# Two steps to a PSUM bank, and a block's share of attention over two turns of 16 steps

### Which function is being tuned?

```python
xn = _layernorm(x, axis=-1)                                   # x: 6250 x 256, 100000 edges sorted by dst
x = x + gnn(xn, edge_index) + mix(xn)                          # two GCN layers; linear attention, 8 heads
x = x + ffn(_layernorm(x, axis=-1))                            # 8 experts, the best 2 of each row
# one GCN layer:
out = segment_sum((x @ W)[src] * norm[:, None], dst) + b; h = elu(out)
# linear attention:
q = elu(q) + 1; k = elu(k) + 1                                 # q, k, v are projections of xn
context = einsum('bhnd,bhne->bhde', k, v)
attn = einsum('bhnd,bhde->bhne', q, context) / max(q . sum(k), 1e-6)
out = attn @ Wproj.T + bproj
```

### Which lines change?

Two steps share a PSUM bank, so eight results fit in the same four banks. TensorE waits for adds only ahead of an even step, and VectorE's add of an even step waits for both products of the pair. The selecting matrices are made 10 steps ahead, with 16 slots. A block's share of the attention now starts in its own turn and ends in the next; the hand-overs inside it are 4 to 8 steps apart, and the last block's end follows the last step.

```diff
-ROWS, SELS, FOUR = 32, 12, 4
+ROWS, SELS, FOUR = 32, 16, 4
-AHEAD = 6
 PSB = 4
+SUMS = 2 * PSB
+AHEAD = SUMS + 2
         def step_bank(s):
-            return step_ps[s % PSB][:, 0:D]
+            return step_ps[s // 2 % PSB][:, s % 2 * D:(s % 2 + 1) * D]
         def step_add(v, layer, s, block):
-            if s > 0:
-                v.wait_ge(sem(f"added{layer}"), s)
             to = acc[:, bass.ds(block, D)]
-            v.tensor_tensor(to, to, step_bank(s), ALU.add).wait_op(sem(f"summed{layer}"), s + 1, "sem-ge"
-                                                                   ).then_inc(sem(f"added{layer}"), 1)
+            if s % 2 == 0:
+                if s > 0:
+                    v.wait_ge(sem(f"added{layer}"), s)
+                v.tensor_tensor(to, to, step_bank(s), ALU.add).wait_op(
+                    sem(f"summed{layer}"), min(s + 2, STEPS), "sem-ge").then_inc(sem(f"added{layer}"), 1)
+            else:
+                v.tensor_tensor(to, to, step_bank(s), ALU.add).wait_op(
+                    sem(f"added{layer}"), s, "sem-ge").then_inc(sem(f"added{layer}"), 1)
         def step_sum(t, layer, s, here):
-            if s < PSB:
+            if s < SUMS:
                 t.wait_ge(sem(f"selected{layer}"), s // FOUR + 1)
-            else:
-                t.wait_ge(sem(f"added{layer}"), s - PSB + 1)
+            elif s % 2 == 0:
+                t.wait_ge(sem(f"added{layer}"), s - SUMS + 2)
         def vector_steps(v, layer, between):
-            for s in range(0, 2 * FOUR, FOUR):
+            for s in range(0, AHEAD + 2, FOUR):
                 four_selects(v, layer, s)
...
# layer 0, vector: q and k of block i
-                        if k == 8:
+                        if k == 14:
# layer 0, tensor: projections of block i, then its context in the next turn
-                        if k == 3:
+                        if k == 8:
-                        if k == 13:
-                            ...
+                        if k == 5 and not is_first:
+                            context(i - 1)
                     tensor_steps(t, 0, between)
+                    context(NT - 1)
...
# layer 1, vector
-                        if k == 5:
+                        if k == 12:
                             v.wait_ge(sem("a_den"), i + 1)
-                        if k == 11:
+                        if k == TURN - 1:
                             v.wait_ge(sem("w_hi"), i + 1)
-                        if k == TURN - 2:
-                            ...
+                        if k == 10 and not is_first:
+                            finished(i - 1)
# layer 1, tensor
-                        if k == 3:
+                        if k == 7:
                             t.wait_ge(sem("a_qt"), i + 1)
-                        if k == 8:
-                            ...
-                        if k == 11:
-                            ...
+                        if k == 1 and not is_first:
+                            transposed(i - 1)
+                        if k == 7 and not is_first:
+                            mixed(i - 1)
                     tensor_steps(t, 1, between)
+                    transposed(NT - 1)
+                    mixed(NT - 1)
```

More of the change, by code:

```diff
@@ L64 @@
 DEN_MIN = 1e-6
-AHEAD = 6
 PSB = 4
-assert AHEAD >= PSB + 2 and SELS == 3 * FOUR and STEPS <= SG * P - FOUR
+SUMS = 2 * PSB
+AHEAD = SUMS + 2
+assert AHEAD % FOUR == 2 and SELS >= AHEAD + FOUR + 2 and SELS % FOUR == 0 and STEPS <= SG * P - FOUR
 def gps_layer(nc, x, src, dst, wqkv, wproj, bproj, gw1, gb1, gw2, gb2, wr, br, wide, vectors, out):
@@ L812, in _, with context @@
                     t.matmul(ps_k[:, 0:KC], zero[:, 0:P], zero[:, 0:KC], start=True, stop=False, skip_group_check=True)
+                    def context(i):
+                        t.wait_ge(sem("m_k"), i + 1)
+                        t.wait_ge(sem("m_v"), i + 1)
+                        for c in range(KC):
+                            t.matmul(ps_c[:, c * P:(c + 1) * P], vv[:, c * P:(c + 1) * P], qk[:, c * P:(c + 1) * P],
+                                     start=False, stop=False, skip_group_check=True)
+                            ins = t.matmul(ps_k[:, c:c + 1], qk[:, c * P:(c + 1) * P], valid[:, i:i + 1],
+                                           start=False, stop=False, skip_group_check=True)
+                        ins.then_inc(sem("m_kv"), 1)
                     def between(i, k):
@@ L1007, in _, with weights, load_x @@
                 def _(a):
-                    def loads(i, is_first):
-                        if not is_first:
+                    def weights(i):
+                        if i > 0:
+                            a.wait_ge(sem("w_lo"), i)
+                            for to, of in ((w_hi, whi), (w_lo, wlo)):
+                                a.dma_start(to[:, (i - 1) * SPLIT:i * SPLIT], of[:, :].bitcast(F32)).then_inc(sem("w_st"), 16)
+                        a.dma_start(wraw[:, :], wide[:, i * SPLIT:(i + 1) * SPLIT]).then_inc(sem("w_raw"), 16)
+                    def load_x(i):
+                        if i > 0:
                             a.wait_ge(sem("a_xadd"), i)
@@ L1015, in loads, with mixed @@
                             a.dma_start(xb[0:TAIL, :], x[i * P:N, :]).then_inc(sem("a_x"), 16)
[L1016 to L1035, removed]
+                    def mixed(i):
                         a.wait_ge(sem("a_t2"), i + 1)
@@ L1039, in one @@
                         a.wait_ge(sem("a_o"), i + 1)
-                        if not is_first:
+                        if i > 0:
                             a.wait_ge(sem("a_node"), i)
                         a.activation(mixb[:, :], ps_o[:, 0:D], ACT.Copy).then_inc(sem("a_mix"), 1)
+                    def one(i):
+                        if i > 0:
+                            a.wait_ge(sem("a_t"), i)
+                        a.activation(qc[:, :], tile(node, i), ACT.Copy).then_inc(sem("a_qc"), 1)
+                        weights(i)
+                        a.wait_ge(sem("a_t"), i + 1)
+                        a.activation(qt[:, :, :].rearrange("p c n -> p (c n)"), ps_t[:, 0:KC * P], ACT.Copy
+                                     ).then_inc(sem("a_qt"), 1)
+                        if i > 0:
+                            mixed(i - 1)
+                        a.wait_ge(sem("w_raw"), i * 16 + 16)
+                        if i > 0:
+                            a.wait_ge(sem("w_st"), i * 32)
+                        a.activation(whi[:, :], wraw[:, :], ACT.Copy).then_inc(sem("w_hi"), 1)
+                        load_x(i)
                     for i in range(NT):
-                        one(i, i == 0)
+                        one(i)
+                    mixed(NT - 1)
                     a.wait_ge(sem("w_lo"), NT)
@@ L1051, in _, with finished @@
                 def _(v):
+                    def finished(i):
+                        v.wait_ge(sem("a_x"), i * 16 + 16)
+                        v.wait_ge(sem("a_qd"), i + 1)
+                        v.wait_ge(sem("a_t"), i + 1)
+                        v.tensor_tensor(tile(node, i), xb[:, :], b_proj[:, :], ALU.add).then_inc(sem("a_xadd"), 1)
+                        v.wait_ge(sem("a_xadd"), i + 1)
+                        v.wait_ge(sem("a_mix"), i + 1)
+                        v.tensor_tensor(tile(node, i), tile(node, i), mixb[:, :], ALU.add).then_inc(sem("a_node"), 1)
                     def between(i, k):
                         is_first = i == 0
-                        if k == 0 and i == NT - 1:
-                            v.wait_ge(sem("a_xadd"), NT - 1)
-                            v.memset(xb[:, :], 0.0).then_inc(sem("a_xzero"), 1)
-                        if k == 5:
+                        if k == 12:
                             v.wait_ge(sem("a_den"), i + 1)
@@ L1068, in between @@
                                             ).then_inc(sem("a_qd"), 1)
-                        if k == 11:
+                        if k == 10 and not is_first:
+                            finished(i - 1)
+                            if i == NT - 1:
+                                v.wait_ge(sem("a_xadd"), NT - 1)
+                                v.memset(xb[:, :], 0.0).then_inc(sem("a_xzero"), 1)
+                        if k == TURN - 1:
                             v.wait_ge(sem("w_hi"), i + 1)
@@ L1072, in between, with transposed, mixed @@
                                             ).then_inc(sem("w_lo"), 1)
-                        if k == TURN - 2:
[L1074 to L1080, removed]
                     vector_steps(v, 1, between)
+                    finished(NT - 1)
                 @block.tensor
                 def _(t):
+                    def transposed(i):
+                        t.wait_ge(sem("a_qd"), i + 1)
+                        if i > 0:
+                            t.wait_ge(sem("a_qdt"), i)
+                        for c in range(KC):
+                            ins = t.transpose(ps_t2[:, c * P:(c + 1) * P], qd[:, c * P:(c + 1) * P], ident[:, :])
```

(8 more changed lines are left out.)

### What did one profiled run look like?

How to read it: one execution, slowest core, us unless ns; L and a number is a source line. 1 busy time by engine, 2 the same in 40 slices (tenths; PEclk the granted TensorE clock), 3 DMA queues, 4 the chain that set the end, 5 groups by cost and what they waited for, 6 DMA issues and landing times. The chain is left out here.

```text
span 3340.8 us, 45225 instructions
## 1 busy us (share of the span) xinstructions
PE 2365.7 (71%) x10847; PEld 1763.4 (53%) x10847; DVE 1748.7 (52%) x4268; ACT 620.9 (19%) x1318; POOL 1968.7 (59%) x2107
## 2 busy tenths in 40 slices
PE   3367766776666778356665566666669499999998
PEld 2144444444444446234443344444448399999997
DVE  6144444444444456244454445545556766676765
ACT  2000000000000005000010011011106444444443
POOL 1566666666666663666666666666643145555554
PEclk9677788788888879667777767777789599999999
DMA  6333333333333322444444445444431465555551
GB/s 160 120 92 90 90 89 90 90 89 89 88 90 90 90 82 78 117 138 141 139 145 135 140 144 146 139 143 147 143 102 56 153 204 148 145 147 150 148 148 20
DMA packets 177902, 397.25 MB, mean 119 GB/s; under 512 B 42393, under 2 KB 96570, under 8 KB 169514
## 3 DMA queue, kind: packets, MB, share of 16 engines
q0 software_dynamic: 96800, 233.29, 26.9%
q1 hardware_dynamic: 50926, 103.38, 8.7%
q10 hardware_dynamic: 30012, 58.67, 5.1%
HBM read 322.87 MB, written 75.01 MB: 119 GB/s over the span
## 5 line engine op out<-in xcount | busy, mean ns | idle before, releaser
L644 POOL DMA_INDIRECT rows<-rows_layer,srcs x1564 | 1539.8, 985 | 787.9 <-issue 385.4
L705 PE MATMUL l_bank<-rows,sel 128*128 x3332 | 1160.5, 479 | 639.0 <-issue 245.8
L695 DVE TENSOR_TENSOR acc<-acc,l_bank 128x256 f32 x1666 | 699.0, 420 | 1255.3 <-remote 578.5
L705 PEld LDWEIGHTS l_bank<-rows,sel 128*128 128x128 f32 x3332 | 696.9, 232 | 984.8 <-issue 463.4
L1638 PE MATMUL ps_y<-whl,hhi 128*128 128x512 f32 x896 | 320.8, 398 | 0.0
L1594 POOL DMA_INDIRECT out<-ys,g_sum x112 | 180.4, 1611 | 200.2 <-DVE ys L1550 174.1
L673 DVE TENSOR_TENSOR sel<-iota_n,dloc 128x512 f32<-128x512 f32 x418 | 286.5, 686 | 20.1 <-issue 20.1
L1509 ACT ACTIVATE hr<-ffn_bank,vec 128x256 f32<-128x256 f32 x448 | 213.1, 476 | 375.1 <-PE ffn_bank L1450 339.6
L1448 PE MATMUL ffn_bank<-xh,whl 128*128 128x256 f32 x896 | 252.2, 281 | 2.4 <-DVE xl L1524 2.4
L830 PE MATMUL l_bank<-w_qkv,xt 128*128 128x512 f32 (+1 forms) x392 | 194.6, 654 | 83.6 <-issue 55.4
L1449 PE MATMUL ffn_bank<-xl,whl 128*128 128x256 f32 x896 | 252.1, 281 | 0.0
(11 more groups left out here) (273 smaller groups left out, 2219.3 us busy)
## 6 DMA issues: line engine op xcount, KB each, us to landing
whl<-w_hi SPq DMA_DIRECT2D x32, 1024.0 KB
whl<-w_lo SPq DMA_DIRECT2D x32, 1024.0 KB
rows<-rows_layer,srcs POOLq DMA_INDIRECT x1564
w_qkv<-wide ACTq DMA_DIRECT2D x49, 335.0 KB
w_hi<-whi ACTq DMA_DIRECT2D x49, 335.0 KB
w_lo<-wlo ACTq DMA_DIRECT2D x49, 335.0 KB
rows_layer<-acc SPq DMA_DIRECT2D x25, 256.0 KB, 2.1
rows_x<-acc SPq DMA_DIRECT2D x7, 910.0 KB
```

The source lines that it names most:

```text
L644: pool.indirect_dma_start(rows[:, (n + 1) % ROWS, :], None, table[layer], bass.IndirectOffsetOnAxis(ap=srcs[:, n:n + 1], axis=0)).then_inc ...
L695: v.tensor_tensor(to, to, step_bank(s), ALU.add).wait_op(sem(f"summed{layer}"), s + 1, "sem-ge").then_inc(sem(f"added{layer}"), 1)
L705: t.matmul(step_bank(s), sel[:, s % SELS, :], rows_flat[:, bass.ds(slot * D, D)], start=True, stop=True).wait_op(sem(f"here{layer}"), t.to ...
```

### What were the times without the change?

| | before |
|---|---|
| median of 3 runs | 3350.73 us (3345.44 to 3353.94) |
| profiled execution | 3342.67 us |
| its span | 3340.8 us |
| PE busy | 2365.7 us (71%) |
| POOL busy | 1968.7 us (59%) |
| DVE busy | 1748.7 us (52%) |
| ACT busy | 620.9 us (19%) |

### What was expected?

The prediction took the message steps to hold back POOL's gathers, with POOL the next limit. About 60% of a 241 us ceiling, 145 us, off 3,350 us gave 3,205 us, range 3,095 to 3,320 us.

### Faster or slower?

The edit hardly moved the run time (-0.29%).

The change took the time from 3348.33 to 3337.55 us (medians of 16 and 15 runs): a ratio of 0.9971, 95% interval 0.9963 to 0.9979. That is 11 us where 145 had been forecast.

What follows compares the result with a forecast made beforehand.

Steps and rivals of the forecast that it cites:

- the steps hold POOL back: In both attention layers, gathers wait for message steps to free row buffers; POOL (busy 0.996 us of 1.471 per gather) limits next.
- TensorE's waits for VectorE's adds: In the attention layers' steps, 122.8 us of waiting, to be eased by eight steps of PSUM and half the semaphore waits.
- those ahead of the projection: TensorE's waits before the projection, 55.4 us, to be eased by putting 4 to 8 steps between the halves of a hand-over.
- 60% of GpSimd's 241 us ceiling: Both layers' buffer waits cut to 0.33 us each would save 241 us; about 60%, 145 us, was expected.
- 168 us that were counted as avoidable: For 1,091 gathers, 279 freed-buffer waits costing 260.3 us would lose 168 us if each took 0.33 us.
- The sign: Whole kernel: faster was given 0.83, the same 0.09, slower 0.08.
- no work goes away: In the two attention layers, the change was said to remove no work, only to loosen waits between engines.
- both layers go at one pace: Gathers in both attention layers keep the same pace, 1.471 and 1.472 us each before the change.
- The pair's extra wait: Each pair's first add waits for a second step; 0.05 us lost in each of 833 pairs makes it 3,390 us.

### Why was the prediction wrong?

**The main cause.** While GpSimd's indirect gathers run, TensorE's signals that a product is done are held back, by up to 14.1 us in the trace after (a projection with its last product recorded to 752.86 us was read by ScalarE at 766.97 us). In GpSimd's pauses they come far more densely. A layer's time is therefore close to GpSimd's issuing time, 782 gathers 1.26 us apart or 985 us, plus the pauses that the steps' signals need, and the change touched neither much: the layers took 1169.5 and 1165.7 us before, 1164.0 and 1158.5 us after. With the gathers taken out the changed kernel took 2465.91 us, and with the same bytes loaded by plain transfers from SyncE 2486.36 us, on a chip where the kernel before took 3318.01 us. With gathers kept, but sent to buffers that no step reads or waits for, it took 4343.85 us.

**Step that failed: "the steps hold POOL back", as a matter of ring depth and hand-overs.** The prediction took TensorE's waits for VectorE's adds (122.8 us) and those ahead of the projection (55.4 us, a row with no releaser) as costs of short coupling, which eight steps of PSUM and longer hand-overs would absorb. The coupling is a real cost, but only where no gathers run: there the change is worth 76 us (2542.2 to 2465.91 us). Beside gathers TensorE runs eight steps ahead instead of four and then waits all the same: its waits for the adds became fewer and longer and rose to 246.3 us. Nor did the longer hand-overs absorb theirs: TensorE's waits ahead of all the attention's products were 144.9 us before and 138.0 us after, as those ahead of the context's grew while those ahead of the projection went. The causality read the other way round fits the runs: GpSimd's gathers hold the steps back, even where no step depends on them (0.34 passes of TensorE per us beside them, 3.8 after them), and only then do the steps hold GpSimd back by not freeing buffers.

**Step that failed: 60% of GpSimd's 241 us ceiling.** GpSimd's waits for a freed buffer were taken as time to be won, 241 us if each were as short as an undisturbed start. They are the pauses in which many of the signals get through, 2.20 signals per us against 0.34 elsewhere in the first layer after the change. Of the 168 us that were counted as avoidable between 200 and 1,900 us, 60% would be 101 us; the waits fell from 260.3 to 233.5 us, by 27, and a gather with its pause went from 1.471 to 1.465 us in the first layer. 11 us came in all, and the longer ring alone, without the longer hand-overs, gives as much as far as can be told (a ratio of 0.9975 on its own, 0.9971 with the rest).

**What was right.** The sign, at a thirteenth of the size that was forecast; that no work goes away; that both layers go at one pace (1.465 and 1.462 us a gather after). The pair's extra wait, the feared way to a slower time, did no visible harm: the ring alone, which has it, is 0.25% faster than before.

**What the rows had said.** In the first layer of the kernel before, SyncE had 274.2 us of waits for a release that the trace could not name; that was the clue. In the changed kernel's trace VectorE and ScalarE were released microseconds after TensorE's last recorded product (one projection ended at 622.28 us and was read at 630.30 us), and more slack between instructions hardly shortened the waits here. The Trainium skill, "Perfetto Trace Analysis", section "Tensor Engine Instruction (MATMUL, LD_WEIGHTS)", says that a matmul's end in a profile is estimated, and that its signal goes out once PSUM has acknowledged the write. The traces agree that recorded end and signal are two things, and do not show the acknowledgement: the two lie 0.02 us apart once a layer's gathers are over, and 8.0 us in that projection.

**Left open.** Whether the signal itself or the write behind it is held was not separated, as the trace only models when a product ends. Nor was it tried whether plain transfers issued by GpSimd hold signals as indirect ones do. And it may be the gathers under way rather than GpSimd's issuing that count: at the end of the first layer the held signals came 2.6 us after GpSimd was done with its last gather (1237.93 us), and 0.6 us after the last of its packets (1239.90 us).

### What carries over to other kernels?

When two engines of a chain are idle at once and the wait is put down to an unnamed or long finished releaser, compare the recorded end of the producer with the start of its consumer before giving the chain more slack. Where GpSimd issues indirect transfers back to back, do not count on TensorE's signalled steps to overlap with them: 833 steps took 713 us without gathers, 1,164 us beside gathers that wait for the steps (985 us of issuing), and 1,661 us beside gathers that do not. Loads issued from another engine, where the rows allow it, are worth far more than a deeper ring: 832 us here (3318.01 to 2486.36 us, with consecutive rows in place of the right ones), against 8 us for the longer ring alone. Fewer indirect transfers were not tried. Running a kernel with one engine's stream sent to dead buffers tells a dependence from an interference.

### What did the runs show of the hardware?

- GpSimd's indirect gathers slow TensorE's signalled steps without any dependence between them: 135 passes in 400 us beside 289 gathers, 1,884 in 500 us after them. It isn't the bytes: 64-byte rows (8 GB/s) leave the pace at 1.451 us a gather, and plain loads at 153 GB/s cost 20 us in all.
- The Trainium skill, "DMA: Bandwidth & Descriptors", section "SWDGE vs HWDGE vs iDMA", says that the descriptors of transfers from GpSimd are written by software there, and those from SyncE by hardware. The runs fit that divide: 128 KB loads from SyncE hold next to nothing, gathers from GpSimd do, with rows of 1 KB and of 64 bytes. That the software is the reason is not shown.
- Held signals, once released, come 0.04 us apart, several steps and a projection in 0.3 us (652.0 to 652.2 us in the trace after). Beside the gathers that nothing waits for, the 83 signals of steps kept between 300 and 1,100 us all lie within 0.02 us of one grid of 0.70 us; what sets it is not shown.
- The granted clock follows the stalls: 0.51, the lower level of 1.2 GHz nearly throughout, while TensorE waits beside gathers into buffers that nothing reads; 0.98 and 0.99, the level of 2.4 GHz, where steps run without them; 0.77 in the first layer of the changed kernel.
